# Two chunks' squares in one half-height tile each, and picked chunks of 30, in a factorisation-tower kernel

## The chip, the cores and the metric

The kernel runs on one core of a Trainium2 chip. The metric is the device time of one execution in microseconds (us); lower is better. The engines are TensorE (PE in the profile, PEld for its weight loads), VectorE (DVE), ScalarE (ACT), GpSimd (POOL) and SyncE (SP).

## The reference, cut to what matters

512 samples each look up 39 rows of 16 numbers in 39 tables. Two layers of pairwise products with learned contractions follow, then a small three-layer network.

```python
e = stack([tbl_f[ids[:, f]] for f in range(39)], axis=1)        # 512 x 39 x 16
z0 = einsum('bid,bjd->bdij', e, e).reshape(B, D, 39 * 39)       # products of features
cur0 = relu(einsum('bdk,kl->bld', z0, W0))                      # 128 outputs
next_h, direct0 = split(cur0, 2, axis=1)                        # 64 and 64
z1 = einsum('bid,bjd->bdij', e, next_h).reshape(B, D, 39 * 64)
cur1 = relu(einsum('bdk,kl->bld', z1, W1))                      # 128 outputs
z = sum(concatenate([direct0, cur1], axis=1), axis=-1)          # 192 numbers a sample
h = concatenate([z, dense_ctx], axis=1)
y = relu(relu(h @ W_top1 + b1) @ W_top2 + b2) @ W_top3
```

## The kernel before

The samples are cut into 17 chunks (`SIZES`, L21): one of 18, fifteen of 32, one of 14. A chunk of n samples is a tile of 16 n columns, at most 512. `x` holds for each of the 128 partitions five features (`POS`, chosen by `BLOCKS`, L44 to L53), so that every pair of features meets on some partition.

First layer of a chunk (`contract0`, L288): VectorE multiplies pairs of the five features into a ring of four product buffers (`prod`, `RING`); TensorE contracts them in seven tiles (`TILES0`). Six of the tiles come from three units of two full 128-row products (`PAIRS0`, L492). The seventh is a unit of its own, made by two half-height multiplications: the squares of the fifth feature on partitions 0 to 63 (L498), and the first feature by the fifth on 64 to 127 (L500). Second layer (`contract1`, L300): ten units of two tiles each, `x` by `h`, where `h` is the first 64 outputs of the first layer, spread over the partitions by four DMAs of ScalarE's queue (L432). So a chunk has 27 tiles, and every fp32 tile is two TensorE instructions in the profile, each with its weight load. TensorE takes its instructions in the order written: the first layer of chunk c+1 stands within the second layer of chunk c, ahead of unit `L0_AT[c]` (L66). The accumulators are two PSUM banks for each layer, by the parity of the chunk.

Chunks 0 to 3 are "picked" (`PICKED`): GpSimd gathers their rows into `e`, in three groups of 39 partitions, 11 gathers (6 for chunk 0) of one DMA each (L250), and TensorE places them on the partitions by matmuls with a 0/1 matrix (`pick`, L343 to L355); ScalarE copies the result into `x` (L459). From chunk 4 on SyncE stores the gathered rows to DRAM (`x_pair`, L229, L232), and GpSimd loads them for two chunks at once, position by position, by five indirect DMAs (`load_pair`, L255 to L265), in the order 0, 1, 2, 3, 4. A chunk of 32 needs 10 gathers: 30 samples lie in the three groups, and two in a tail on ten further partitions. GpSimd issues gathers and loads in one fixed order: all of chunks 0 to 5 and four gathers of chunk 6, then the first pair's load, then 20 gathers, the next pair's load, and so on.

The small network (L312 to L341) runs for the first 498 samples within the last chunk, and for the last 14 behind it. Its last matmul (L338) has one weight column.

Of the kernel before, what the change touches and what calls it, by code (L numbers as in the profile page):

```python
# [6 lines left out]
ALU = mybir.AluOpType  # L7
# [5 lines left out]
P = 128  # L13
F = 39
# [14 lines left out]
PICKED = 4  # L29
GATHERS = [6, 11, 11, 11] + [10] * 12 + [5]  # L30
IDS = sum(GATHERS)
# [12 lines left out]
BLOCKS = (  # L44
    "fil1ua259Bh4qznxm6eDs7gv0ko8y3bAtdpwrcjCu0ts1b2768z3xBow4enlq5AgkC9drivjapfcDhmy"
    "6450rzw1Cbl2dhkoq3sBxu7iv8njAaD9epmycftgy0Azs1djg2nu3p45wmf6eq7Ccvit9DrlxakbBho8"
    "3021hlu4D5n6fvtBre8wm9Akiasdy7bqjxpocgCzc9613Cx2yeBsj4f5ziptA7lorvuh8makwq0bngDd"
    "0qprjc284d3yDwxe5vostl6Bg7kzn9fuAa1ibmCh9807qhjf3Agp4yx5slC2d6ow1tzaeuvrkbDBcinm"
    "0mondDv2zb3eglAhr5y76juCtws8i4f9Bqaxpkc10hige147aqAw2Bx3tmrosk6Dj8Cfpbn9ylvzduc5"
    "0ljkB1qntAc537p4vdmfgrz629xhs8iaDoCbueywyB1v52mquo3idkz7rDf6txg89Cahn0pblwjcsAe4"  # L50
    "df0exb851wsrn27ktC4uA6ph39ozjyBmagilqcvDvx0who1ruagkf2n34b9A5tjDeqiy6sB7pdCm8zlc"
    "0abclsp1mgej2iyAvC3n4oxf9u5kB6wht7zqdD8rh1ekq2topB836a04iArCn5dxDy7mjvgu9wlfszbc"
)  # L53
POS = 5
REST = POS - 1
HALF = P // 2
V = 8
# [3 lines left out]
PAIRS0 = [[(0, 1), (0, 2)], [(1, 2), (1, 3)], [(3, 0), (3, 2)]]  # L61
U0 = len(PAIRS0) + 1
U1 = POS * HB // 2
TILES0 = 2 * U0 - 1
TILES1 = POS * HB
L0_AT = [5, 0, 3, 4] + [3] * (CH - 5)  # L66
AHEAD = 4
ES = 3
WARM_UP = 11
RING = 4  # L70
XS = 2
# [8 lines left out]
def tower(nc, ids, table_starts, x_index, x_row, h_row, row_key, dense_t, table, w0a, w0b, w1, wt1, b1, wt2, b2, wt3, out):  # L80
    with ExitStack() as ctx:
# [89 lines left out]


        def unit0(c, k):
            return k if c == 0 else U0 + (c - 1) * (U0 + U1) + L0_AT[c - 1] + k

        def unit1(c, k):
            return U0 + c * (U0 + U1) + k + (U0 if c + 1 < CH and k >= L0_AT[c] else 0)

# [3 lines left out]
        def x_at(c):  # L182
            return x[:, c // 2 % XS, :, pair_at(c):pair_at(c) + WIDTHS[c]]
# [11 lines left out]
        def loaded_of(m):  # L195
            return 16 * (m // XS)
# [90 lines left out]
        def _(pe):  # L287
            def contract0(c, k):  # L288
                if k == 0 and c >= 2:
                    pe.wait_ge(h_ready, c - 1)  # L290
                u = unit0(c, k)
                pe.wait_ge(prod_ready, u + 1)
                for n in range(2 if k < U0 - 1 else 1):
                    t = 2 * k + n
                    ins = nc.tensor.matmul(acc0[c % 2][:, 0:WIDTHS[c]], w0_sum[:, t, :],  # L295
                                           prod[:, u % RING, n, 0:WIDTHS[c]],
                                           start=(t == 0), stop=(t == TILES0 - 1))
                ins.then_inc(contracted, 1)

# [63 lines left out]
            pe.wait_ge(w0_ready, 1)  # L363
            for k in range(U0):
                contract0(0, k)
            pe.wait_ge(x_ready[0], POS)
# [6 lines left out]
            for c in range(CH):  # L373
                if c == 2:
                    pick(3)
                for k in range(U1):
                    if c + 1 < CH and k == L0_AT[c]:
# [3 lines left out]
                        for k0 in range(U0):  # L381
                            contract0(c + 1, k0)
                    contract1(c, k)
# [21 lines left out]
        def _(act):  # L405
# [4 lines left out]
            def take_h(c):  # L410
                act.wait_ge(contracted, unit0(c, U0 - 1) + 1)
                if c >= 2:
# [63 lines left out]
        def _(dve):  # L476
            def room(u):
                if u >= RING:
                    dve.wait_ge(contracted, u - RING + 1)

            def product0(c, k):
                for a in ((0, 1, 2), (3,), (), (REST,))[k]:
                    if c < PICKED:
                        dve.wait_ge(x_ready[c], a + 1)
                    elif c % 2 == 0:
                        dve.wait_ge(x_in[c // 2 % XS][a], loaded_of(c // 2))
                u = unit0(c, k)
                room(u)
                if k < U0 - 1:
                    (own, first), (_, second) = PAIRS0[k]  # L490
                    others = x_at(c)[:, first:second + 1:second - first, :]
                    nc.vector.tensor_tensor(  # L492
                        prod[:, u % RING, :, 0:WIDTHS[c]],
                        x_at(c)[:, own, :].unsqueeze(1).broadcast_to([P, 2, WIDTHS[c]]), others,
                        ALU.mult).then_inc(prod_ready, 1)
                else:
                    rest = x_at(c)[:, REST, :]
                    nc.vector.tensor_tensor(prod[0:HALF, u % RING, 0, 0:WIDTHS[c]], rest[0:HALF, :],  # L498
                                            rest[0:HALF, :], ALU.mult)
                    nc.vector.tensor_tensor(prod[HALF:P, u % RING, 0, 0:WIDTHS[c]], x_at(c)[HALF:P, 0, :],  # L500
                                            rest[HALF:P, :], ALU.mult).then_inc(prod_ready, 1)

# [29 lines left out]
            for n in range(PARTS):  # L532
# [4 lines left out]
                                    ALU.add).then_inc(w0_ready, 1)  # L537
            for k in range(U0):
                product0(0, k)
            dve.wait_ge(h_row_in, 16)  # L540
            nc.vector.tensor_scalar(pick_h[:, :, :], h_row_sb[:, :, :], key_sb[:, PARTS:], None,
                                    ALU.is_equal).then_inc(picks_ready, 1)
            for c in range(CH):
                for k in range(U1):
                    if c + 1 < CH and k == L0_AT[c]:
                        for k0 in range(U0):
                            product0(c + 1, k0)
# [10 lines left out]


def layer0_rows(rows):  # L560

    ij = np.full((P, TILES0), F * F)
    ji = np.full((P, TILES0), F * F)
    pairs = [[pair] * P for pair in sum(PAIRS0, [])] + [[(REST, REST)] * HALF + [(0, REST)] * HALF]
    taken = set()
    for t in range(TILES0):
        for p in range(P):
            a, b = pairs[t][p]
            i, j = rows[p, a], rows[p, b]
            if max(i, j) < F and frozenset((i, j)) not in taken:  # L570
                taken.add(frozenset((i, j)))
                ij[p, t] = i * F + j
                ji[p, t] = j * F + i if i != j else F * F
    assert len(taken) == F * (F + 1) // 2
    return ij, ji
# [82 lines left out]
```

## Time and profile before

| | before |
|---|---|
| median of 3 runs | 434.63 us (434.5 to 435.18) |
| the profiled execution | 432.95 us |
| its span, first to last instruction | 431.1 us |
| PE busy | 422.3 us (98%) |
| DVE busy | 299.3 us (69%) |
| POOL busy | 253.6 us (59%) |
| ACT busy | 39.7 us (9%) |
| mean granted TensorE clock | 0.998 |

All times within the execution count from the start of its span. Matmuls overlap their neighbours' ends, and these ends are modelled, so the distance from start to start is what one costs.

### The profile page before, as it was taken

The numbers are of one execution on the slowest core, as the hardware profiler recorded it, in microseconds if no ns is written. First come the engines' busy times: TensorE is split into PE (matmuls) and PEld (weight loads), VectorE is DVE, ScalarE is ACT, GpSimd is POOL, SyncE is SP. The second block draws the span as 40 slices with busy tenths as digits, with TensorE's granted clock in tenths as the row PEclk, the third lists the DMA queues.
The fourth block names the chain that finished last, engine by engine and source line by source line (L and its number), as shares of the span: only waits on it lengthen the run. The fifth ranks groups of instructions, "written<-read, shape, count | busy, mean of one in ns | idle before, by whom it ended". The sixth has DMA issues, their size and how long they took to land.

```text
span 431.1 us, 3201 instructions
## 1 busy us (share of the span) xinstructions
PE 422.3 (98%) x1140; PEld 207.1 (48%) x1140; DVE 299.3 (69%) x297; ACT 39.7 (9%) x73; POOL 253.6 (59%) x205
## 2 busy tenths in 40 slices
PE   8999699999999999999999999999999999999998
PEld 3675544644444444444444444444444444445655
DVE  3337197486878787878778787877778877868500
ACT  1231300300000000000000000000000000000023
POOL 5878778788888788788868885888540015000000
PEclk9999999999999999999999999999999999999999
DMA  4631533139152916380448225650765052412000
GB/s 135 184 67 12 97 42 68 14 42 275 51 103 80 265 23 110 121 225 14 78 114 212 64 26 133 208 103 5 140 217 97 0 93 59 74 24 43 0 1 2
DMA packets 24214, 39.03 MB, mean 91 GB/s; under 512 B 6345, under 2 KB 11653, under 8 KB 24070
## 3 DMA queue, kind: packets, MB, share of 16 engines
q10 hardware_dynamic: 9648, 17.19, 20.1%
q0 software_dynamic: 9808, 17.66, 15.3%
q1 hardware_dynamic: 4742, 3.98, 3.3%
q8 instruction: 9, 0.15, 0.1%
q14 instruction: 7, 0.06, 0.0%
HBM read 21.62 MB, written 1.00 MB: 52 GB/s over the span
## 4 chain that ended last, share of the span: by engine, by line
PE 88%; POOL 7%; issue 2%; DMA 2%; ACT 0%; DVE 0%
PE acc L307 62%; PE acc L295 20%; POOL e L250 7%; PE h_ps L354 2%; PE acc L329 2%; PE h_ps L319 2%; DMA e<-table,rows_sb 1%; DMA starts_sb<-table_starts 1%; PE acc L338 0%; POOL rows_sb L269 0%; ACT x L459 0%; DVE zin_b L524 0%; ACT cur L440 0%; ACT h_sb L451 0%; ACT y_sb L454 0%
## 5 line engine op out<-in xcount | busy, mean ns | idle before, releaser
L307 PE MATMUL acc<-prod,w_sb 128*128 128x512 f32 (+2 forms) x680 | 278.4, 567 | 0.4 <-DVE prod L511 0.4
L511 DVE TENSOR_TENSOR prod<-x,h 128x1024 f32<-128x1024 f32 (+2 forms) x170 | 195.0, 1161 | 57.9 <-PE acc L307 29.9
L250 POOL DMA_INDIRECT e<-table,rows_sb x164 | 204.3, 1246 | 49.9 <-issue 49.1
L307 PEld LDWEIGHTS acc<-prod,w_sb 128*128 128x128 f32 x680 | 128.9, 190 | 148.0 <-issue 144.9
L295 PE MATMUL acc<-prod,w_sum 128*128 128x512 f32 (+2 forms) x238 | 99.2, 568 | 1.5 <-ACT x L459 1.4
L492 DVE TENSOR_TENSOR prod<-x 128x1024 f32<-128x1024 f32 (+2 forms) x51 | 58.5, 1162 | 42.1 <-ACT x L459 24.0
L261 POOL DMA_INDIRECT x<-x_pair,index_sb x35 | 48.4, 1382 | 56.4 <-DVE prod L511 39.1
L295 PEld LDWEIGHTS acc<-prod,w_sum 128*128 128x128 f32 x238 | 45.0, 190 | 52.5 <-issue 49.8
L440 ACT ACTIVATE cur<-acc 128x512 f32<-128x512 f32 (+2 forms) x17 | 9.7, 572 | 180.7 <-PE acc L307 175.3
L419 ACT ACTIVATE h_direct<-acc 128x512 f32<-128x512 f32 (+2 forms) x17 | 9.7, 572 | 162.3 <-PE acc L295 155.9
L524 DVE TENSOR_REDUCE zin_b<-cur 128x32 f32<-128x512 f32 (+2 forms) x17 | 11.0, 649 | 11.4 <-ACT cur L440 11.4
L354 PE MATMUL h_ps<-e,pick_x 128*128 128x176 f32 (+2 forms) x102 | 14.8, 302 | 2.7 <-DMA e<-table,rows_sb 2.7
L354 PEld LDWEIGHTS h_ps<-e,pick_x 128*128 128x128 f32 x102 | 14.2, 190 | 4.3 <-DMA e<-table,rows_sb 3.1
L498 DVE TENSOR_TENSOR prod<-x 64x512 f32<-64x512 f32 (+2 forms) x17 | 11.1, 651 | 7.5 <-PE acc L307 7.5
L360 PE MATMUL acc<-zeros 128*128 128x512 f32 x22 | 11.9, 708 | 1.5 <-DVE zeros L528 1.5
L518 DVE TENSOR_REDUCE zin_a<-h_direct 64x32 f32<-64x512 f32 (+2 forms) x17 | 11.1, 651 | 0.5
L500 DVE TENSOR_TENSOR prod<-x 64x512 f32<-64x512 f32 (+2 forms) x17 | 11.2, 658 | 0.2
L459 ACT ACTIVATE x<-h_ps 128x512 f32<-128x512 f32 (+1 forms) x17 | 9.4, 553 | 17.0 <-PE h_ps L354 17.0
L329 PE MATMUL acc<-h_sb,wt_sb 128*128 128x498 f32 (+1 forms) x32 | 8.8, 421 | 0.0
L360 PEld LDWEIGHTS acc<-zeros 128*128 128x128 f32 x22 | 4.9, 230 | 7.6 <-issue 6.2
L329 PEld LDWEIGHTS acc<-h_sb,wt_sb 128*128 128x128 f32 x32 | 4.9, 191 | 3.2 <-issue 3.2
L533 DVE TENSOR_SCALAR pick_x<-x_row_sb,key_sb 128x640 f32<-128x640 f32 x3 | 1.6, 589 | 5.8 <-DMA key_sb<-row_key 5.8
(26 smaller groups left out, 40.6 us busy)
## 6 DMA issues: line engine op xcount, KB each, us to landing
h<-h_direct ACTq DMA_DIRECT2D x60, 256.0 KB, 5.9
e<-table,rows_sb POOLq DMA_INDIRECT x164, 3.1
w_sb<-w SPq DMA_DIRECT2D x1, 1280.0 KB, 8.7
x_pair<-e SPq DMA_DIRECT2D x36, 24.4 KB
x<-x_pair,index_sb POOLq DMA_INDIRECT x35, 5.6
wt_sb<-wt SPq DMA_DIRECT2D x1, 512.0 KB, 7.5
w_ij<-w0a ACTq DMA_DIRECT2D x1, 448.0 KB, 5.0
w_ji<-w0b ACTq DMA_DIRECT2D x1, 448.0 KB, 6.4
```

The costliest lines, as they stand in the source:

```text
L250: pool.indirect_dma_start(out=e[:, c % ES, k * D:(k + 1) * D], out_offset=None, in_=table, in_offset=bass.IndirectOffsetOnAxis(ap=rows_sb[ ...
L261: pool.indirect_dma_start(out=x[:, m % XS, a, 0:sum(WIDTHS[c] for c in chunks)], out_offset=None, in_=x_pair[m][0:F, :], in_offset=bass.In ...
L295: ins = nc.tensor.matmul(acc0[c % 2][:, 0:WIDTHS[c]], w0_sum[:, t, :], prod[:, u % RING, n, 0:WIDTHS[c]], start=(t == 0), stop=(t == TILES ...
L307: ins = nc.tensor.matmul(acc1[c % 2][:, 0:WIDTHS[c]], w1_sb[:, t, :], prod[:, u % RING, n, 0:WIDTHS[c]], start=(t == 0), stop=(t == TILES1 ...
L329: ins = nc.tensor.matmul(h2_ps[m][:, lo:hi], wt2_sb[:, k, m * P:(m + 1) * P], h1_sb[:, k, lo:hi], start=(k == 0), stop=(k == M1 - 1))
L354: ins = nc.tensor.matmul(x_ps[c][a][:, first:first + width], pick_x[:, r, a, :], e[:, c % ES, 0:width], start=True, stop=True)
L360: nc.tensor.matmul(warm_ps[:, :], zeros[:, 0:P], zeros[:, :], start=True, stop=True)
L492: nc.vector.tensor_tensor(prod[:, u % RING, :, 0:WIDTHS[c]], x_at(c)[:, own, :].unsqueeze(1).broadcast_to([P, 2, WIDTHS[c]]), others, ALU. ...
L498: nc.vector.tensor_tensor(prod[0:HALF, u % RING, 0, 0:WIDTHS[c]], rest[0:HALF, :], rest[0:HALF, :], ALU.mult)
L500: nc.vector.tensor_tensor(prod[HALF:P, u % RING, 0, 0:WIDTHS[c]], x_at(c)[HALF:P, 0, :], rest[HALF:P, :], ALU.mult).then_inc(prod_ready, 1)
L511: nc.vector.tensor_tensor(prod[:, u % RING, :, 0:WIDTHS[c]], x_at(c)[:, a, :].unsqueeze(1).broadcast_to([P, 2, WIDTHS[c]]), h[:, c % 2, 2 ...
L518: nc.vector.tensor_reduce(zin_a[NF1:P, FIRST[c]:FIRST[c] + SIZES[c]], h_direct[NF1:P, c % 2, 0:WIDTHS[c]].rearrange("p (b d) -> p b d", d= ...
```

## The change

Features are arranged anew over the partitions (`BLOCKS`), and the spare places are filled with real features (`FILL`), so that all pairs of unlike features lie in the six full tiles, and the fifth feature takes all 39 values within partitions 0 to 63 and again within 64 to 127. The seventh tile is therefore only the squares of the fifth feature, over 64 rows; even chunks use the lower half, odd ones the upper (`half_of`).

From chunk 4 to 15 the first layers of an even chunk and of the odd one behind it stand together (`BEHIND`), within the odd chunk before them: first one unit of squares for both (two half-height multiplications, two matmuls of 64 rows into different banks), then three units for each chunk. Chunks 0 to 3 and 16 stay alone, with their squares last. `take_h` of both chunks of a pair follows on ScalarE.

Chunk sizes become 18, three of 30, twelve of 32, one of 20; picked chunks then take 10 gathers and no more than 160 columns for each group, the last takes 7.

```diff
-SIZES = [18] + [32] * 15 + [14]
+SIZES = [18] + [30] * 3 + [32] * 12 + [20]
-GATHERS = [6, 11, 11, 11] + [10] * 12 + [5]
+GATHERS = [6] + [10] * 15 + [7]
-U0 = len(PAIRS0) + 1
+U0 = len(PAIRS0)
+SQUARES = 2 * U0
+TILES0 = SQUARES + 1
+BEHIND = [(1,), (2,), (3,)] + [(c + 1, c + 2) if c % 2 else () for c in range(PICKED - 1, CH - 2)] + [(CH - 1,), ()]
+L0_AT = [5, 0, 3, 4] + [3] * (CH - 4)
...
+        def half_of(c):
+            return slice(HALF, P) if c % 2 else slice(0, HALF)
...
-            def contract0(c, k):
-                if k == 0 and c >= 2:
-                    pe.wait_ge(h_ready, c - 1)
+            def contract0(group):
+                both = len(group) > 1
+                if group[0] >= 2:
+                    pe.wait_ge(h_ready, group[-1] - 1)
...
+                def squares():
+                    u = squares_unit(group)
+                    pe.wait_ge(prod_ready, u + 1)
+                    for c in group:
+                        ins = nc.tensor.matmul(acc0[c % 2][:, 0:WIDTHS[c]], w0_sum[half_of(c), SQUARES, :],
+                                               prod[half_of(c), u % RING, 0, 0:WIDTHS[c]],
+                                               start=both, stop=not both)
+                    ins.then_inc(contracted, 1)
+
+                if both:
+                    squares()
+                for c in group:
+                    for k in range(U0):
+                        products(c, k)
+                if not both:
+                    squares()
...
-                if c + 1 < CH:
-                    if c + 1 < PICKED:
-                        take_x(c + 1)
-                    take_h(c + 1)
-                else:
+                for n in BEHIND[c]:
+                    if n < PICKED:
+                        take_x(n)
+                    take_h(n)
+                if c + 1 == CH:
...
+            def square(group):
+                for c in group:
+                    need_x(c, REST)
+                u = squares_unit(group)
+                room(u)
+                for c in group:
+                    rest = x_at(c)[half_of(c), REST, :]
+                    ins = nc.vector.tensor_tensor(prod[half_of(c), u % RING, 0, 0:WIDTHS[c]], rest, rest, ALU.mult)
+                ins.then_inc(prod_ready, 1)
```

## Rows read from the trace of the kernel before

**Rows 1.** The page: span, and busy time of each engine.
```profile
span 431.1 us, 3201 instructions
PE 422.3 (98%) x1140; PEld 207.1 (48%) x1140; DVE 299.3 (69%) x297; ACT 39.7 (9%) x73; POOL 253.6 (59%) x205
```
**Rows 2.** The chain that ended last: start us, length us, what held it.
```profile
41.58 6.41 DMA e<-table,rows_sb
48.04 4.62 PE h_ps L354 x30
...
347.20 17.17 PE acc L307 x40
364.37 6.01 PE acc L295 x14
...
387.54 2.65 PE acc L295 x14
```
**Rows 3.** Timeline of PE, early chunks: start us, length us, line, tiles, count.
```profile
21.19 2.18 PE L370 MATMUL h_ps<-h_direct,pick_h 128*128 128x288 f32 x8 [0.59 <-ACT h_direct L419]
...
40.35 5.01 PE L307 MATMUL acc<-prod,w_sb 128*128 128x288 f32 x20
48.04 4.61 PE L354 MATMUL h_ps<-e,pick_x 128*128 128x176 f32 x30 [2.67 <-DMA e<-table,rows_sb]
...
92.11 19.05 PE L307 MATMUL acc<-prod,w_sb 128*128 128x512 f32 x44
111.00 6.17 PE L295 MATMUL acc<-prod,w_sum 128*128 128x512 f32 x14
```
**Rows 4.** Groups by line and shape: busy us, mean ns, idle before.
```profile
L295 PE MATMUL acc<-prod,w_sum 128*128 128x512 f32 x210 | 92.8, 593 | 1.4 <-ACT x L459 1.4
L498 DVE TENSOR_TENSOR prod<-x 64x512 f32<-64x512 f32 x15 | 10.2, 683 | 6.3 <-PE acc L307 6.3
```
**Rows 5.** Timeline around the one-column matmuls of L338, in short windows.
```profile
422.02 0.35 PE L307 MATMUL acc<-prod,w_sb 128*128 128x224 f32 x1
422.31 1.83 PE L338 MATMUL acc<-h_sb,wt_sb 128*1 128x498 f32 x4
...
424.07 0.46 PE L307 MATMUL acc<-prod,w_sb 128*128 128x224 f32 x1
424.07 0.30 PEld L307 LDWEIGHTS acc<-prod,w_sb 128*128 128x128 f32 x2 [0.84 <-issue]
424.36 0.73 PE L307 MATMUL acc<-prod,w_sb 128*128 128x224 f32 x3
```
**Rows 6.** Timeline of POOL: gathers (L250), loads of the first two pairs (L261).
```profile
12.54 0.96 POOL L250 DMA_INDIRECT e<-table,rows_sb  x1 [0.27 <-POOL rows_sb L269]
...
38.57 1.15 POOL L250 DMA_INDIRECT e<-table,rows_sb  x1 [0.30 <-issue]
...
95.12 0.95 POOL L261 DMA_INDIRECT x<-x_pair,index_sb  x1 [0.30 <-issue]
...
101.59 1.35 POOL L261 DMA_INDIRECT x<-x_pair,index_sb  x1 [0.31 <-issue]
...
141.46 0.96 POOL L261 DMA_INDIRECT x<-x_pair,index_sb  x1 [0.30 <-issue]
```
**Rows 7.** DMA issues, us to landing: at 38.57; at 101.59; all of L261.
```profile
e<-table,rows_sb POOLq DMA_INDIRECT x1, 2.5
...
x<-x_pair,index_sb POOLq DMA_INDIRECT x1, 8.9
...
DMA to landing us min/median/max: 2.8/5.6/11.0
```
**Rows 8.** Timeline without PE: chunk 3's spread of h, chunk 4's first products.
```profile
92.94 5.42 ACTq L432 DMA_DIRECT2D h<-h_direct  x4
...
108.14 3.50 DVE L492 TENSOR_TENSOR prod<-x 128x1024 f32<-128x1024 f32 x3 [1.99 <-DMA x<-x_pair,index_sb]
```
**Rows 9.** One stretch: us, busy of PE, PEld, DVE, ACT, POOL; PEclk; DMA share; GB/s.
```profile
46.00:48.00 2.00, 0.00 (x0) 0.00 (x0) 0.00 (x0) 0.41 (x1) 1.70 (x2) 1.00 0.77 194
```

More of the change, by code:

```diff
@@ L363, in _ @@
             pe.wait_ge(w0_ready, 1)
-            for k in range(U0):
-                contract0(0, k)
+            contract0((0,))
             pe.wait_ge(x_ready[0], POS)
@@ L380, in _ @@
                             pe.wait_ge(x_ready[c + 1], POS)
-                        for k0 in range(U0):
-                            contract0(c + 1, k0)
+                        contract0(BEHIND[c])
                     contract1(c, k)
@@ L487, in product0 @@
+            def product0(c, k):
+                for a in ((0, 1, 2), (3,), ())[k]:
+                    need_x(c, a)
                 u = unit0(c, k)
                 room(u)
[L489 to L501, printed above, removed]
+                (own, first), (_, second) = PAIRS0[k]
+                others = x_at(c)[:, first:second + 1:second - first, :]
+                nc.vector.tensor_tensor(
+                    prod[:, u % RING, :, 0:WIDTHS[c]],
+                    x_at(c)[:, own, :].unsqueeze(1).broadcast_to([P, 2, WIDTHS[c]]), others,
+                    ALU.mult).then_inc(prod_ready, 1)
@@ new lines, in square, with products0 @@
+            def square(group):
[7 more added lines that the diff above has]
+                ins.then_inc(prod_ready, 1)
+            def products0(group):
+                if len(group) > 1:
+                    square(group)
+                for c in group:
+                    for k in range(U0):
+                        product0(c, k)
+                if len(group) == 1:
+                    square(group)
@@ L537, in _ @@
                                     ALU.add).then_inc(w0_ready, 1)
-            for k in range(U0):
-                product0(0, k)
+            products0((0,))
             dve.wait_ge(h_row_in, 16)
@@ L544, in _ @@
                 for k in range(U1):
-                    if c + 1 < CH and k == L0_AT[c]:
-                        for k0 in range(U0):
-                            product0(c + 1, k0)
+                    if k == L0_AT[c] and BEHIND[c]:
+                        products0(BEHIND[c])
                     product1(c, k)
@@ L557, in blocks, with filled @@
     return np.array([DIGITS.index(s) for s in BLOCKS]).reshape(P, POS)
+def filled(rows):
+    out = rows.copy()
+    for u, s in enumerate(FILL):
+        out[u * V:(u + 1) * V][rows[u * V:(u + 1) * V] == F] = DIGITS.index(s)
+    return out
 def layer0_rows(rows):
@@ L563, in layer0_rows @@
     ji = np.full((P, TILES0), F * F)
-    pairs = [[pair] * P for pair in sum(PAIRS0, [])] + [[(REST, REST)] * HALF + [(0, REST)] * HALF]
+    pairs = sum(PAIRS0, [])
     taken = set()
-    for t in range(TILES0):
+    for t in range(SQUARES):
         for p in range(P):
-            a, b = pairs[t][p]
-            i, j = rows[p, a], rows[p, b]
-            if max(i, j) < F and frozenset((i, j)) not in taken:
+            i, j = rows[p, pairs[t][0]], rows[p, pairs[t][1]]
+            if i != j and frozenset((i, j)) not in taken:
                 taken.add(frozenset((i, j)))
                 ij[p, t] = i * F + j
-                ji[p, t] = j * F + i if i != j else F * F
-    assert len(taken) == F * (F + 1) // 2
+                ji[p, t] = j * F + i
+    assert len(taken) == F * (F - 1) // 2
+    for half in (range(HALF), range(HALF, P)):
+        taken = set()
+        for p in half:
+            i = rows[p, REST]
+            if i not in taken:
+                taken.add(i)
+                ij[p, SQUARES] = i * F + i
+        assert len(taken) == F
     return ij, ji
@@ L627 @@
     w0 = with_zero_row(a["L0_rec_W0"])
-    ij, ji = layer0_rows(rows)
+    ij, ji = layer0_rows(filled(rows))
     tables = [a[f"tbl_{f}"] for f in range(F)]
@@ L633 @@
         "table_starts": by_gather(np.broadcast_to(starts, (B, F))),
-        "x_index": np.where(rows < F, rows, 0).astype(np.int32),
-        "x_row": np.where(rows < F, rows, 0).T.astype(np.float32)[None],
+        "x_index": filled(rows).astype(np.int32),
+        "x_row": filled(rows).T.astype(np.float32)[None],
         "h_row": (np.arange(HB)[:, None] * (P // V) + np.arange(P) // V).astype(np.float32)[None],
```

70 lines of the change are left out of this document (43 added, 27 removed).

## The prediction

> **What bounds the kernel now.** I read the page's busy times first: TensorE is busy for 422.3 of 431.1 us [rows 1], so only what shortens or delays its queue can move the end. The chain of waits says the same: from 48.04 us on it is matmuls alone, up to the last chunk's tail [rows 2]. Then the timeline of PE, for where it does stand: the one wait above 1 us before the end is 2.67 us ahead of chunk 2's picks, on a gather [rows 3]. Last GpSimd's timeline, because its queue sets when chunks can begin: it runs gathers without a break until the first pair's load [rows 6], and VectorE waited 1.99 us for that load [rows 8], which its lead over TensorE just covered.
>
> **What a matmul costs.** 40 instructions of 512 columns take 17.17 us, 429.2 ns each; 14 of 224 take 2.65 us, 189.3 ns each [rows 2]. That is 0.833 ns a column and 2.5 ns besides, so 402.6 ns at 480 columns, 269.3 at 320, and 13.3 ns less for 160 than for 176. A tile is two instructions: 210 records of L295 are 7 tiles of 15 chunks, twice [rows 4]. A chunk has 54.
>
> **Part 1: narrower early chunks, up to the first layer of chunk 4 (now at 111.00 us [rows 3]).** On TensorE's side:
> - Picks: 20 of the 30 instructions of each of three chunks go from 176 to 160 columns, 3 x 20 x 13.3 ns = -0.80 us.
> - Chunk 1 and chunk 2 (54 instructions each), chunk 3's first layer (14) and its first four units (16): 138 x 26.6 ns = -3.67 us.
> - The gather wait. Chunk 0's last 20 instructions (288 columns, 242.6 ns) begin at 40.35, so PE is free at 45.20 and starts the picks at 48.04: 2.84 us [rows 3]. The 28th gather is what it waits for, issued at 41.58 and landed 6.41 us later [rows 2]; after the change it is the 26th, now issued at 38.57 and landing in 2.5 us, at 41.1 [rows 6, 7]. PE comes there at about the same 45.2 as now, so even at 6.4 us of landing the wait is gone: -2.84 us.
> - The new half-height tiles: changing the array's tile shape. No row of before has a 64-row matmul, but L338's one-column matmuls change the shape of the tile too, and back [rows 5]. Going in, the last L307 starts at 422.02 and lasts 0.19 to the next start, but L338 starts at 422.31: 0.10 us late. Its four of 498 columns (417.5 ns) end at 423.98; L307 starts at 424.07, with its weight load beside it instead of ahead of it, and its second at 424.36 instead of 0.19 later: 0.09 + 0.10 us. The way in there loads one weight column; with 128 I take it to be like the way out, 0.195 us each way, 0.39 us a group of squares. The ends: nothing, if this kind of change needs none, and 0.71 us, if each way shows a whole weight load (0.19 us, [rows 1], 207.1 us by 1140 is 0.18) and a matmul's whole tail (0.593 less 0.429, [rows 4]). A change of shape has no way to give time back. Chunk 0 pays only the way in, since PE waits for ScalarE behind it [rows 3]; chunks 1 to 3 pay both: +1.37 us.
>
> Together -5.94: TensorE comes to chunk 4's first layer at 105.1 us.
>
> On the data's side: GpSimd's gathers from 12.54 to 95.12 are 57, 1.449 us each [rows 6]; three fewer put each load 4.35 us earlier, the last (position 4) at 97.2. The squares of a pair stand first, and they need position 4, which before was needed last. It landed in 8.9 us, crowded by chunk 3's spread of h, which began 2.2 us ahead of the loads [rows 7, 8]; the median of all such loads is 5.6 [rows 7]. The spread hangs on chunk 3's first layer, which moves about as far as the loads (picks -0.80, 80 instructions -2.13, the wait -2.84, three and a half shape changes +1.17: -4.6), so the crowding stays nearly whole: 8.9 would be 106.1, 5.6 would be 102.8. VectorE's two squares add 2 x 0.683 us [rows 4]: product ready at 104.2 to 107.5. I take 106.6, near the crowded end. So TensorE now waits for data, about 1.5 us, and chunk 4 starts at 106.6: -4.4 us (ends -5.9 and -3.5). The early shape changes lie within this wait. A wait of that length costs no clock by the profile: PE stood idle throughout 46 to 48 us at a granted clock of 1.00, its 2.4 GHz level [rows 9].
>
> **Part 2: the samples come back at the end.** Chunk 3's last 24 instructions: 24 x 26.6 ns = -0.64. The last chunk is 320 wide instead of 224: 54 x 80 ns = +4.32. In the network behind it, 36 instructions lose 5 ns, and ScalarE and VectorE take about 0.1 us more each for the last chunk: 0. So parts 1 and 2 give -4.4 - 0.64 + 4.32 = -0.7 us. What was saved early was mostly work moved.
>
> **Part 3: the squares in pairs.** Six pairs. Before, a pair's two seventh tiles are four instructions, 4 x 429.2 ns = 1.72 us. After, they are four of 64 rows, on different rows and into different banks. Bounds: none beside another, 1.72 us; the two chunks wholly beside each other, 0.86 us. In every PE timeline here instructions start in the order written, and the order is chunk a's first, a's second, b's first, b's second. a's second uses the rows of a's first and must follow it; b's first can stand beside a's second; b's second follows. That is three steps, 1.29 us, a saving of 0.43 a pair, and I take that. Against it 0.39 for the shape changes: -0.04 a pair, six pairs -0.24; the last chunk alone pays +0.39. Part 3 is +0.15 us.
>
> The Trainium skill ("TensorE: Matmul & The Clock Gate", Part 3, "Measured speedup vs the span model") gives a pack of tiles in different rows the time of one matmul and some 4 ns for each further one. No run here shows it; taken for a whole tile of two instructions it is the second rival below, and the same page's finding that matmuls keep their order in start and end ("The mechanism") is on the side of three steps.
>
> **What else moves, and its cover.** VectorE does one half-height product a chunk instead of two (L498, L500): 17 x 0.65 us less on an engine that is 69% busy [rows 1], worth nothing. `take_h` of the odd chunk of a pair waits on ScalarE until VectorE has made the last product of the running chunk; behind it in the queue stand its four spreads (5.4 us, [rows 8]) and `take_cur1`, whose matmuls end some three units, 5.2 us, later than VectorE's product; and the spread h is needed a chunk (17.2 us) later. It costs nothing; without that cover up to 1 us a pair. The pairs from the second on: chunk 5's third unit comes 43 us after chunk 4's start, about 150; the load's position 4, issued at 141.5 before [rows 6] and 4.35 earlier now, lands by 148 even at 11.0 us, the longest of any [rows 7]. Covered by 1 us, later pairs by more.
>
> **Sum.** -0.7 + 0.15 = -0.55 us. The profiled execution of 432.95 becomes 432.4. It lies 1.68 below the median of the runs; the same step from the median is 434.63 - 0.55 = 434.1 us.
>
> **Rivals.**
> 1. No overlap (slower; the change doesn't do what it says): the 64-row matmuls run one after another, and six pairs pay only the shape change. Speaks for it: no row shows two matmuls at once. Against: rows and banks are apart. -0.7 + 7 x 0.39 = +2.0: 436.7 us. It decides as soon as a pair saves less than about 0.2 us.
> 2. Full overlap: b's two beside a's two, 0.86 saved a pair: -0.7 + 6 x (0.39 - 0.86) + 0.39 = -3.1: 431.5 us. Against it the order of the instructions.
> 3. The first pair's data come early: the spread no longer crowds the loads, TensorE is not held, chunk 4 starts at 105.1. Another -1.5: 432.5 us. For it the median load's 5.6 us; against, that spread and load move together.
>
> **How the numbers follow.** The forecast 0.52, rival 1 0.24, rival 2 0.10, rival 3 0.14. The forecast's own range is wide beside its distance from nothing: free shape changes would take 2.7 us off it (431.4), 0.71 a group would add 2.2 (436.3), the data at 107.5 another 0.9. About 0.2% (0.87 us) is what a measurement of this kernel can tell from none. Within the forecast I give faster, same, slower 0.35, 0.50, 0.15; rival 1 0, 0.2, 0.8; rivals 2 and 3 0.95, 0.05, 0. Sum: faster 0.41, same 0.32, slower 0.27. The range goes from just below rival 2 to just above rival 1: 431.0 to 437.0; the forecast's own is 432.4 to 435.6.
>
> **What would show it.** In the timeline of PE the starts of the four squares' instructions in a pair: 0, 0.43, 0.43 and 0.86 us for three steps; 0, 0.43, 0.86, 1.29 for rival 1; two starts together at 0 for rival 2. The first full-height matmul behind them some 0.1 us late with its weight load beside it, for the shape change. No wait on a gather ahead of chunk 2's picks. Chunk 4's first layer at about 106.6 us, with VectorE's square waiting for an `x` load until about 105 and PE for VectorE; at 105.1 without a wait for rival 3. A last chunk 4.3 us longer. Waits of PE for h, or a wait of several us at a later pair, would show that I have the cover wrong.

## The result, and the profile after

The changed kernel takes 429.99 us in the median, the kernel before 434.63 in the same rounds; the ratio is 0.991 (95% interval 0.9885 to 0.9939). One of its seven runs, of 435.32 us at a granted clock of 0.991, was in a slower state; the ratio leaves it out, and the median of the other six is 429.57 us. Two further measurements, on two chips, gave 0.994 (0.9918 to 0.9963) and 0.991 (0.9885 to 0.9937). By these ratios it is faster by 0.6 to 0.9%, 2.6 to 4 us, where 0.5 us was forecast, and its time lies 1.0 us below the range. The profiled execution took 429.08 us against 432.95, 3.9 us less. Between the medians lie 4.6 us because the profiled execution of before was 1.68 us below its median and that of after 0.91 below.

The page of after, in the form of [rows 1]:

```profile
span 427.2 us, 3177 instructions
PE 419.7 (98%) x1140; PEld 202.7 (47%) x1140; DVE 289.3 (68%) x280; ACT 39.1 (9%) x73; POOL 260.4 (61%) x204
```

TensorE is as full as before; its queue has become shorter. Where, shows the chain that ended last (start us, length us), which answers to [rows 2]; L335 are the squares, L326 the product tiles of the first layer, L355 the second layer:

```profile
105.73 1.13 PE acc L335 x4
106.90 10.57 PE acc L326 x24
...
149.44 1.06 PE acc L335 x4
150.50 10.50 PE acc L326 x24
...
378.89 3.23 PE acc L326 x12
382.12 0.73 PE acc L335 x2
382.85 17.60 PE acc L355 x48
```

A pair's whole first layer is 1.06 + 10.50 = 11.56 us, where two chunks took 2 x 6.01 = 12.02 [rows 2]: 0.46 us less a pair, not the 0.04 of the prediction. Chunk 4's first layer starts at 105.73 instead of 111.00 [rows 3]. The last chunk's starts at 378.73 instead of 387.38, by the timelines of PE of before and of after:

```profile
387.38 2.81 PE L295 MATMUL acc<-prod,w_sum 128*128 128x224 f32 x14
```

```profile
378.73 1.51 PE L326 MATMUL acc<-prod,w_sum 128*128 128x320 f32 x5
```

With these two points the span falls into three stages:

| stage | before | after | difference | predicted |
|---|---|---|---|---|
| start to chunk 4's first layer | 111.00 | 105.73 | -5.27 | -4.4 |
| to the last chunk's first layer | 276.38 | 273.00 | -3.38 | -0.88 |
| to the end of the span | 43.72 | 48.47 | +4.75 | +4.71 |
| sum | 431.1 | 427.2 | -3.90 | -0.57 |

(The prediction rounds its sum to -0.55.) The second stage's miss is 2.5 us: six pairs by 0.42. The first stage's is 0.9. The third was right to 0.04 us.

In the first stage the wait ahead of chunk 2's picks [rows 3] is gone, and the wait for position 4 is there, as forecast. The timeline of after (PE twice, POOL's last load of the pair, VectorE, PE; in brackets the idle time before and what ended it):

```profile
39.63 5.12 PE L355 MATMUL acc<-prod,w_sb 128*128 128x288 f32 x20
44.59 4.24 PE L402 MATMUL h_ps<-e,pick_x 128*128 128x160 f32 x30
...
97.23 1.50 POOL L289 DMA_INDIRECT x<-x_pair,index_sb  x1 [0.31 <-issue]
...
104.20 1.39 DVE L552 TENSOR_TENSOR prod<-x 64x512 f32<-64x512 f32 x2 [4.36 <-DMA x<-x_pair,index_sb]
...
105.73 1.13 PE L335 MATMUL acc<-prod,w_sum 64*128 64x512 f32 x4 [1.21 <-DVE prod L552]
```

The load was issued at 97.23 (97.2 in the prediction) and was there after 6.94 us, between the median load's 5.6 and the crowded 8.9 [rows 7]. In the two further profiled executions of the changed kernel it took 7.8 and 7.6 us, and chunk 4 started at 106.74 and 106.90, where the prediction has 106.6.

Now the four squares of the second pair. These are PE's instructions in the timeline of after, seen through short windows, some of a few nanoseconds: each line lists what was under way in its window (start of the first, length, count), in order of the windows.

```profile
148.85 0.59 PE L355 MATMUL acc<-prod,w_sb 128*128 128x512 f32 x1
149.37 0.69 PE L335 MATMUL acc<-prod,w_sum 64*128 64x512 f32 x1
...
149.37 0.70 PE L335 MATMUL acc<-prod,w_sum 64*128 64x512 f32 x2
...
149.37 1.12 PE L335 MATMUL acc<-prod,w_sum 64*128 64x512 f32 x3
...
150.43 1.55 PE L326 MATMUL acc<-prod,w_sum 128*128 128x512 f32 x3
```

The first line's matmul lets its successor start at 148.85 + 0.43 = 149.28; the squares start at 149.37, 0.09 late. The second of them has begun before 149.38, the third not before 149.895, and the first full-height tile follows at 150.43. So there are two steps of two instructions, not three steps: 149.37 to 149.90 and 149.90 to 150.43. This is the second rival's picture. The first step is 0.53 long instead of 0.43. The last line holds the way back: three full-height instructions take 1.55 us there, where three at the usual distance take 2 x 0.43 + 0.59 = 1.45, so the step behind 150.43 is 0.53 again. The weight loads of the same stretch (PEld) go with it:

```profile
148.42 0.19 PEld L355 LDWEIGHTS acc<-prod,w_sb 128*128 128x128 f32 x1 [0.24 <-issue]
149.37 0.30 PEld L335 LDWEIGHTS acc<-prod,w_sum 64*128 64x128 f32 x4 [0.76 <-issue]
150.43 0.30 PEld L326 LDWEIGHTS acc<-prod,w_sum 128*128 128x128 f32 x2 [0.76 <-issue]
```

The weights of the full-height matmul of 148.85 are loaded one matmul ahead, at 148.42. At both changes of shape the first load begins with the first matmul behind the change, at 149.37 and at 150.43.

### The profile page after: what moved, and what is told of

It reads as the page before. It is cut to its first block, busy times and chain, and to the rows that moved or that the text cites. A ratio compares the mean times of both kernels' runs of the same rounds, so it can differ in the third digit from the quotient of the medians.

```text
span 427.2 us, 3177 instructions
## 1 busy us (share of the span) xinstructions
PE 419.7 (98%) x1140; PEld 202.7 (47%) x1140; DVE 289.3 (68%) x280; ACT 39.1 (9%) x73; POOL 260.4 (61%) x204
## 4 chain that ended last, share of the span: by engine, by line
PE 74%; POOL 17%; issue 5%; DMA 2%; DVE 0%; ACT 0%; DVEq 0%; POOLq 0%
PE acc L355 53%; POOL e L278 16%; PE acc L326 16%; PE acc L377 2%; PE h_ps L367 2%; PE acc L335 2%; DMA x<-x_pair,index_sb 2%; POOL x L289 1%; DMA starts_sb<-table_starts 1%; PE acc L386 0%; POOL rows_sb L297 0%; DVE prod L552 0%; DVE zin_b L585 0%; ACT cur L486 0%; ACT h_sb L497 0%
## 5 line engine op out<-in xcount | busy, mean ns | idle before, releaser
L355 PE MATMUL acc<-prod,w_sb 128*128 128x512 f32 (+3 forms) x680 | 277.8, 568 | 0.5 <-DVE prod L572 0.5
L572 DVE TENSOR_TENSOR prod<-x,h 128x1024 f32<-128x1024 f32 (+3 forms) x170 | 196.7, 1161 | 69.8 <-PE acc L355 51.9
L355 PEld LDWEIGHTS acc<-prod,w_sb 128*128 128x128 f32 x680 | 128.7, 190 | 148.5 <-issue 142.2
L326 PE MATMUL acc<-prod,w_sum 128*128 128x512 f32 (+3 forms) x204 | 85.1, 572 | 1.5 <-ACT x L505 1.3
L540 DVE TENSOR_TENSOR prod<-x 128x1024 f32<-128x1024 f32 (+3 forms) x51 | 57.8, 1160 | 34.9 <-ACT x L505 20.1
L326 PEld LDWEIGHTS acc<-prod,w_sum 128*128 128x128 f32 x204 | 38.0, 190 | 46.9 <-issue 42.9
L486 ACT ACTIVATE cur<-acc 128x512 f32<-128x512 f32 (+3 forms) x17 | 9.7, 572 | 204.8 <-PE acc L355 196.6
L585 DVE TENSOR_REDUCE zin_b<-cur 128x32 f32<-128x512 f32 (+3 forms) x17 | 11.0, 647 | 12.5 <-ACT cur L486 12.5
L552 DVE TENSOR_TENSOR prod<-x 64x512 f32<-64x512 f32 (+3 forms) x17 | 11.2, 657 | 8.3 <-DMA x<-x_pair,index_sb 5.5
L402 PE MATMUL h_ps<-e,pick_x 128*128 128x160 f32 (+1 forms) x102 | 13.9, 293 | 0.0
L335 PE MATMUL acc<-prod,w_sum 64*128 64x512 f32 (+3 forms) x34 | 11.5, 615 | 1.2 <-DVE prod L552 1.2
L579 DVE TENSOR_REDUCE zin_a<-h_direct 64x32 f32<-64x512 f32 (+3 forms) x17 | 11.1, 651 | 0.5
L335 PEld LDWEIGHTS acc<-prod,w_sum 64*128 64x128 f32 x34 | 3.3, 185 | 8.7 <-issue 6.6
```

Of the source, the lines that this page charges most:

```text
L335: ins = nc.tensor.matmul(acc0[c % 2][:, 0:WIDTHS[c]], w0_sum[half_of(c), SQUARES, :], prod[half_of(c), u % RING, 0, 0:WIDTHS[c]], start=bo ...
L355: ins = nc.tensor.matmul(acc1[c % 2][:, 0:WIDTHS[c]], w1_sb[:, t, :], prod[:, u % RING, n, 0:WIDTHS[c]], start=(t == 0), stop=(t == TILES1 ...
L402: ins = nc.tensor.matmul(x_ps[c][a][:, first:first + width], pick_x[:, r, a, :], e[:, c % ES, 0:width], start=True, stop=True)
L540: nc.vector.tensor_tensor(prod[:, u % RING, :, 0:WIDTHS[c]], x_at(c)[:, own, :].unsqueeze(1).broadcast_to([P, 2, WIDTHS[c]]), others, ALU. ...
L552: ins = nc.vector.tensor_tensor(prod[half_of(c), u % RING, 0, 0:WIDTHS[c]], rest, rest, ALU.mult)
L572: nc.vector.tensor_tensor(prod[:, u % RING, :, 0:WIDTHS[c]], x_at(c)[:, a, :].unsqueeze(1).broadcast_to([P, 2, WIDTHS[c]]), h[:, c % 2, 2 ...
```

## The experiments

All ratios are to the kernel before, timed beside on the same chip. The changed kernel ran beside only some of the versions, and its own ratio was 0.991, 0.994 and 0.991. The differences given for the first three versions take 0.991; by 0.994 they would be 1.2 us smaller.

**Are two steps side by side what the pairs gain?** In this version both chunks use the same rows.

```diff
 def half_of(c):
-    return slice(HALF, P) if c % 2 else slice(0, HALF)
+    return slice(0, HALF)
...
-    for c in group:                      # both in PE's and in VectorE's squares
-        ... prod[half_of(c), u % RING, 0, 0:WIDTHS[c]]
+    for n, c in enumerate(group):
+        ... prod[half_of(c), u % RING, n, 0:WIDTHS[c]]
```

> The changed kernel, but both chunks of a pair take their squares on partitions 0 to 63 (two slots of one product buffer), so that their matmuls use the same rows. Theory A (in the changed kernel two matmuls of a pair on different rows run at the same time, two steps of 0.43 us instead of four): the four now follow one another, a pair's squares and six product tiles take 12.4 us instead of 11.56, six pairs +5.1 us: about 4.3 to 5.2 us slower than the changed kernel. Rival (the overlap is worth nothing, the gain is in the chunk sizes and the wait ahead of chunk 4): no difference. Rival (three steps, as predicted, the rest hidden): +2.6 us.

Measured: 1.0044 (1.0018 to 1.0071), 1.3% or 5.7 us slower than the changed kernel's 0.991, and 5.8 us by the spans of the profiled executions (433.0 and 427.2). The chain of waits of this version shows where:

```profile
150.97 1.91 PE acc L335 x4
152.88 10.50 PE acc L326 x24
```

A pair takes 12.41 us instead of 11.56: 0.85 us are two of four instructions, and six pairs make 5.1 of the 5.8; chunk 4 starts 0.8 us later (106.55). Same rows, one after another; other rows, side by side. Both versions write to two banks, so the part of the banks is not tested. A pair gains the 0.86 us of two instructions, less what the change of shape costs.

**What does the change of shape cost?** Here the squares are full-height again, with the pairs left as they are; the two slots of the version above stay.

```diff
-    return slice(HALF, P) if c % 2 else slice(0, HALF)
+    return slice(0, P)
...
-    for half in (range(HALF), range(HALF, P)):      # rows that carry weights of the squares
+    for half in (range(HALF),):
```

> The changed kernel, but every squares tile is 128 rows high again, the weights in the lower half only (the same result); a pair's two tiles follow one another, and the array's tile never changes its shape. Theory A with the shape change at 0.39 us a group: a pair gains 0.39 and loses 0.86, six pairs +2.8, the last chunk -0.39: 2.4 us slower than the changed kernel; and 2.7 us faster than the kernel with both squares on the same rows. Rival (a change of shape costs nothing): 5.1 us slower than the changed kernel, equal to the one with the same rows. The first squares behind a second layer should start 0.43 us behind the last matmul, not 0.52.

Measured: 0.9973 (0.9938 to 1.0007), 0.6% or 2.6 us slower than the changed kernel; forecast 2.4, but the runs in the ratio lay between 430.7 and 435.2 us (for one reason see below), so that this nearness is in part luck. The cost itself is read from the chain of waits:

```profile
153.70 1.72 PE acc L335 x4
155.41 10.30 PE acc L326 x24
```

12.02 us a pair, four steps of 0.43 and nothing besides. The version with the same rows has 12.41, so the change of shape, there and back, costs 0.39 us, just as read from L338's one-column matmuls in the trace of before [rows 5]. The rival (free) is out.

This version's profiled execution shows something else. Its TensorE, with no shape changes to slow it, came to chunk 4 earlier and waited 4.93 us for the loads. The timeline of PE, and busy times by stretch (us, PE, PEld, DVE, ACT, POOL, granted clock, DMA share, GB/s):

```profile
107.89 3.53 PE L335 MATMUL acc<-prod,w_sum 128*128 128x512 f32 x4 [4.93 <-DVE prod L552]
```

```profile
104.00:106.00 2.00, 0.00 (x0) 0.00 (x0) 0.00 (x0) 0.00 (x0) 1.70 (x2) 1.00 0.67 255
...
108.00:109.00 1.00, 1.00 (x2) 0.48 (x3) 1.00 (x2) 0.00 (x0) 0.70 (x2) 0.50 0.17 22
...
111.00:112.00 1.00, 1.00 (x3) 0.38 (x2) 0.69 (x2) 0.00 (x0) 0.86 (x1) 0.97 0.09 8
```

Behind that wait the granted clock is 0.50, the level of 1.2 GHz, and the four squares take 3.53 us instead of 1.72. So a wait here can cost 1.8 us more than its length; after waits of 1.2 to 2.0 us in the changed kernel the clock stayed at 1.00, and so it did during and after the 2.67 us in the kernel before [rows 9]. By its span this execution is 6.2 us longer than the changed kernel's (433.4 and 427.2): 2.2 us are chunk 4's later start, and the other 4.0 are, within 0.2, the 1.8 of the clock and the 2.4 that were forecast for the six pairs and the last chunk.

**What are the chunk sizes worth?** Once the changed kernel with the old ones, once the kernel before with the new ones (the same edit the other way round).

```diff
-SIZES = [18] + [30] * 3 + [32] * 12 + [20]      # in the changed kernel
+SIZES = [18] + [32] * 15 + [14]
-GATHERS = [6] + [10] * 15 + [7]
+GATHERS = [6, 11, 11, 11] + [10] * 12 + [5]
```

> The changed kernel with the chunk sizes and gathers of before (18, fifteen of 32, 14). What the prediction said of the sizes (the early gain is mostly work moved to the last chunk, -0.7 us in all): about 0.7 us slower than the changed kernel. By the changed kernel's trace (chunk 4's first layer at 105.7 us instead of 111.0): the loads of the first pair return to 95.1 to 102, position 4 lands at about 110 and the squares are ready at 112; chunk 4 starts at 112.2 instead of 105.7, +6.5, the rest of chunk 3 +0.6, the last chunk -4.3: 2.8 us slower, and the wait ahead of chunk 2's picks is back.

Measured: 0.9952 (0.9924 to 0.9981), 431.46 us in the median: 1.7 us slower than the changed kernel by the ratios, 2.4 by the spans (429.6 and 427.2). Chunk 4 starts at 111.86 instead of 105.73:

```profile
111.86 1.13 PE L335 MATMUL acc<-prod,w_sum 64*128 64x512 f32 x4 [1.06 <-DVE prod L552]
```

These are 6.1 us, and the rest of chunk 3 costs 0.6 more; the smaller last chunk gives 4.3 back. By the spans this is more than the 0.7 of the prediction and less than the 2.8 expected here.

> The kernel before with the new chunk sizes and gathers alone: no pairs, no 64-row matmuls. Positions 0 to 2 of the first pair are needed first, not position 4. Theory (the first pair's wait is set by position 4, and the sizes are worth what they take from the gather wait and the picks): chunk 4's first layer is bound by TensorE, at 103.6 to 104.3 us instead of 111.0, and then +3.7 us: 3.0 to 3.6 us faster than before, so that pairs and half-height tiles together are worth under 1 us in the changed kernel. What the prediction said of the sizes: 0.7 us faster than before.

Measured, twice: 0.9915 (0.9889 to 0.994) and 0.9924 (0.9895 to 0.9953), medians 430.73 and 431.4. For the second time the changed kernel ran beside it:

> The changed kernel beside the next three on one chip: 0.991 to 0.994 of the kernel before.

> The new chunk sizes alone, beside the changed kernel on one chip. By the two traces (chunk 4's first layer 0.5 us earlier, six pairs without their 0.46 us, the last chunk 0.39 us shorter): 1.9 us slower than the changed kernel, 0.995 to 0.997 of before. Rival (what the runs of two calls gave, 0.9915 and 0.9912: pairs and half-height tiles are worth nothing over the sizes): equal to the changed kernel.

There the medians were 430.08 and 431.40, the ratios 0.991 and 0.992 with intervals that overlap. So the sizes alone bring some 3 of the 4 us; pairs and half-height tiles add some 1.3 us by the medians, which these intervals cannot tell from nothing. Three profiled executions at the same mean clock (0.998) can be set side by side: the span is 431.1 us before, 429.2 with the sizes alone, 427.2 after. The second step, 2.0 us, is about six pairs by 0.46, less the 0.39 of the last chunk and the 0.5 by which chunk 4 starts earlier with the sizes alone. The first measurement of the sizes alone is 2.9 us below the kernel before by the medians (430.73 and 433.60) and 3.7 by the ratio, near the 3.0 to 3.6 of the theory. Its reason failed all the same: chunk 4 was not bound by TensorE. From the timelines of PE of the two executions:

```profile
105.23 6.25 PE L295 MATMUL acc<-prod,w_sum 128*128 128x512 f32 x14 [2.34 <-DVE prod L492]
```

```profile
106.74 7.94 PE L295 MATMUL acc<-prod,w_sum 128*128 128x512 f32 x14 [3.81 <-DVE prod L492]
```

The loads are late here too, and in the second the granted clock falls (0.50 from 108 to 110 us; 7.94 us for what takes 6.25). Why they are late, shows the first execution's timeline of SyncE's queue, ScalarE's queue and POOL, ahead of the loads:

```profile
85.82 5.10 ACTq L432 DMA_DIRECT2D h<-h_direct  x4
86.12 2.23 SPq L229 DMA_DIRECT2D x_pair<-e  x3
...
88.40 2.14 SPq L232 DMA_DIRECT2D x_pair<-e  x1
...
94.88 0.94 POOL L261 DMA_INDIRECT x<-x_pair,index_sb  x1 [4.46 <-DVE prod L511]
```

and the same of the changed kernel:

```profile
85.84 1.13 SPq L257 DMA_DIRECT2D x_pair<-e  x3
87.01 0.79 SPq L260 DMA_DIRECT2D x_pair<-e  x1
87.25 5.27 ACTq L478 DMA_DIRECT2D h<-h_direct  x4
...
90.74 1.31 POOL L289 DMA_INDIRECT x<-x_pair,index_sb  x1 [0.30 <-issue]
```

Chunk 5's stores to DRAM and chunk 3's spread of h come at the same time. Where the stores go first, they are issued in 1.9 us, and POOL loads without a wait in all three profiled executions of the changed kernel; in four executions of versions below it stood about 2 us on the stores even so. Where the spread has begun 0.3 us before, the stores take 4.4 us and POOL stands 4.5 us (the profile puts the wait to VectorE, which had long been done with chunk 1; the second execution's trace puts it to the stores, 5.13 us). TensorE reaches chunk 3's spread earlier when no change of shape holds it, at 85.8 to 85.9 us in the three executions without half-height tiles instead of 87.25 to 87.85 in the three of the changed kernel, and in all three without them the spread is ahead of the stores. The front alone doesn't decide it: the stores hang on chunk 5's gathers, and one version further below had the stores first in one execution and the spread in another.

**Can the wait ahead of chunk 4 go?** The changed kernel was run once more beside these:

> The changed kernel once more, beside the next three on one chip: 0.991 of the kernel before.

It gave 0.994 (0.9918 to 0.9963), a wait of 1.95 us, and chunk 4 at 106.74:

```profile
106.74 1.13 PE L335 MATMUL acc<-prod,w_sum 64*128 64x512 f32 x4 [1.95 <-DVE prod L552]
```

First, position 4 loaded first:

```diff
-                for a in range(POS):
+                for a in (REST, 0, 1, 2, 3):
                     pool.indirect_dma_start(
```

> The changed kernel with the five loads of a pair in the order position 4, 0, 1, 2, 3. Theory B (the first pair's wait of PE, 1.2 us in the changed kernel, comes from the squares standing first while position 4 lands last): position 4 now lands some 6.5 us earlier, the wait goes, chunk 4's first layer starts when TensorE is free, at 104.3 us instead of 105.7: 1.2 to 1.5 us faster than the changed kernel, in its span. Rival (the wait is for the loads as a whole, and moves to the product tiles, which need positions 0 to 2 and 3): the squares start at 104.3, a wait of 1 us or more stands behind them, and the time is the same.

Measured: 0.9897 (0.9864 to 0.9929), 428.82 us; chunk 4 at 105.19 with no wait of PE, 1.55 us earlier:

```profile
105.19 1.13 PE L335 MATMUL acc<-prod,w_sum 64*128 64x512 f32 x4
```

Then the pair's first layers later in chunk 3:

```diff
-L0_AT = [5, 0, 3, 4] + [3] * (CH - 4)
+L0_AT = [5, 0, 3, 6] + [3] * (CH - 4)
```

> The changed kernel with the first pair's first layers ahead of unit 6 of chunk 3 instead of unit 4 (L0_AT), 3.2 us of chunk 3's work that can be done in the wait. Theory B: the wait goes whole, chunk 4's second layer starts 1.2 to 1.5 us earlier, the time is 1.2 to 1.5 us less than the changed kernel's. Rival (the h of chunk 4, which now is made 3.2 us nearer to its use, comes late): a wait ahead of chunk 4's second layer of 1 us or more, no gain.

Measured: 0.9891 (0.9863 to 0.9918), 428.81 us, no wait of PE. Each is some 0.4 to 0.5% below the changed kernel on the same chip, 1.4 us by the medians, as expected. The intervals overlap or touch the changed kernel's, which begins at 0.9918, so it is the traces that decide: the wait is for position 4, and other work can fill it. In both profiled executions the granted clock fell to 0.50 while the small matmuls at the end still ran, and the stretch from the last chunk's `cur1` copy to the end took 6.6 and 7.0 us instead of the 6.2 of the changed kernel beside them.

**Single chunks with full-height squares** (in the version with the later group; a further weight tile whose upper half is zero):

```diff
+            if len(group_of[c]) == 1:
+                return slice(0, P)
...
-    w0_sum[half_of(c), SQUARES, :]
+    w0_sum[half_of(c), SQUARES + (0 if both else 1), :]
```

> The same with the five single chunks' squares on all 128 rows, by a further weight tile whose upper half is zero: only pairs change the tile's shape. Theory: 0.39 us for each change of shape there and back, now with no wait ahead of chunk 4 to hide the four early ones: 1.4 us in front of chunk 4 and 0.39 in the last chunk, 1.6 to 1.8 us faster than with the later group alone, about 3 us faster than the changed kernel. Rival (a half-height tile of one chunk costs as much as a full one): equal to the later group alone.

Measured: 0.9897 (0.986 to 0.9933), 429.03 us: no gain in the median. The chain of waits shows the gain where it was expected, in the last chunk: this version first, then the later group alone.

```profile
380.23 0.54 PE acc L337 x2
380.77 17.40 PE acc L358 x48
```

```profile
381.20 0.73 PE acc L335 x2
381.93 17.60 PE acc L355 x48
```

That is 17.94 against 18.33 us, 0.39 less for one shape change there and back. Chunk 4's squares start 1.0 us earlier (107.17 and 108.13), of the 1.4 expected. But the runs of this version lay between 426.3 and 430.8. It was run again, beside one with position 4 loaded first as well:

> The later group with full-height squares in single chunks, once more: by its profile (424.9 us of span against 428.3) 3.4 us faster than the changed kernel; by its first runs 1 to 2 us.

> The same with position 4 loaded first as well. Theory B's wait is already covered by the later group in its profile, so nothing more there; if the later group leaves a wait for the loads in other executions, which would make its times spread over 4 us, this kernel's times spread less and its median is 1 us or more below it. Rival (the spread has another cause): equal to the later group with full-height single chunks, the same spread.

Measured: 0.9855 (0.9816 to 0.9894), 427.78 us, from 426.4 to 431.2, 2.3 us below the changed kernel's median of 430.08, between the two expectations; with position 4 first 0.9821 (0.9795 to 0.9847), 426.70 us, from 425.9 to 426.7, 1.1 us less, as the theory had it. The timelines of PE at chunk 4, of the former and of the latter:

```profile
107.72 1.13 PE L337 MATMUL acc<-prod,w_sum 64*128 64x512 f32 x4 [1.31 <-DVE prod L555]
```

```profile
106.66 1.13 PE L337 MATMUL acc<-prod,w_sum 64*128 64x512 f32 x4
```

The former's profiled execution (428.73 us) has the spread ahead of the stores (86.12 and 86.57), POOL stands 4.5 us, and the loads are late even for the later group; the earlier one of the same program (426.79 us) had the stores first (85.57, the spread at 86.94). With position 4 first TensorE doesn't wait, and the five runs lie within 0.8 us; but this profiled execution too had the stores first (85.26), so no trace shows position 4 first behind an early spread. This version is 1.8% faster than the kernel before and 0.8% faster than the changed one. That the collision of spread and stores is behind all of the scatter of the times is not shown: only profiled executions can be looked into.

**Which two run side by side?** Widths of 512 and 480 in a pair tell the halves apart.

```diff
-SIZES = [18] + [30] * 3 + [32] * 12 + [20]
+SIZES = [18] + [30] * 3 + [32, 30] * 6 + [32]
...
-GATHERS = [6] + [10] * 15 + [7]
+GATHERS = [6] + [10] * 16
```

> The changed kernel with chunks of 32 and 30 in each pair (the last chunk is 32 then), so that the trace tells the two halves apart: 512 columns on rows 0 to 63, 480 on rows 64 to 127. In the program the order is 512, 512, 480, 480. Theory A: TensorE starts the 480 of the second chunk beside the 512 of the first, ahead of the first chunk's second instruction: starts 512 and 480 together, then, 0.5 us later, 512 and 480 together. Rival (the two instructions of one tile run at once): 512 and 512 together, then 480 and 480.

Measured in one execution. Groups of PE by shape in three windows (147.500 to 147.524, 147.524 to 147.530 and 148.030 to 148.045 us); each lists what is under way or not yet ended in the record:

```profile
L335 PE MATMUL acc<-prod,w_sum 64*128 64x512 f32 x1 | 0.7, 693 | 0.0
L355 PE MATMUL acc<-prod,w_sb 128*128 128x480 f32 x1 | 0.6, 566 | 0.0
...
L335 PE MATMUL acc<-prod,w_sum 64*128 64x480 f32 x1 | 0.7, 667 | 0.0
...
L335 PE MATMUL acc<-prod,w_sum 64*128 64x480 f32 x2 | 1.1, 615 | 0.0
L335 PE MATMUL acc<-prod,w_sum 64*128 64x512 f32 x1 | 0.7, 693 | 0.0
```

First the 512 of chunk a has begun; a few nanoseconds later the 480 of chunk b, although a's second instruction stands between them in the program. In the third window b's second has begun and a's second has not: it follows by 148.06. So b's instructions do not wait for a's: theory A holds, and the order of the program, which the same-rows version kept, did not hold between instructions on different rows.

**How far ahead?** Each squares matmul of a pair in two column halves, eight instructions, a's four ahead of b's four.

> The changed kernel with each squares matmul of a pair in two column halves: eight instructions of 256 columns (about 0.216 us each) in the order a, a, a, a, b, b, b, b. Theory C (TensorE takes up whatever stands for rows that are free, several instructions ahead): four steps of two at once, the four take as long as before: squares and six product tiles together 11.6 to 11.8 us. Rival (it looks one or two matmuls ahead): a's first ones run alone, six to seven steps: 12.0 to 12.3 us. Rival (none): eight steps, 12.4 us or more.

The chain of waits:

```profile
287.98 1.07 PE acc L337 x8
289.05 10.50 PE acc L326 x24
```

11.57 us, as with four instructions (one execution). In the second pair two begin at 150.20, some 14 ns apart, and the further steps begin at 150.52, 150.74 and 150.95. As instructions on the same rows follow one another in the same-rows version, the second of these is b's first, ahead of three matmuls of a. The theory's four steps of two hold.

## Why the prediction was wrong

**The step that failed** is part 3's order: "a's second uses the rows of a's first and must follow it; b's first can stand beside a's second", three steps, 0.43 us saved a pair. It rested on the observation that every instruction in the traces starts in the order written, which the section on the kernel before has as a plain sentence too. All of these used all the rows, so they could not show what happens on different rows; I took a sample without such a case for a rule. The two-width version shows b starting ahead of a's second. The saving is 0.86 - 0.39 = 0.47 a pair (measured 0.46), and six pairs give 2.8 us instead of 0.24. The second rival had mechanism and price (-3.1 us, 431.5 us from the median), and I gave it 0.10 on the strength of the order.

The Trainium skill ("TensorE: Matmul & The Clock Gate", Part 3) says both: the span of a pack is one matmul and a few nanoseconds, "Measured speedup vs the span model", and here the two matmuls of a step start 7 ns apart and last as one; and that matmuls keep the program's order in start and end, "The mechanism", which the two-width version contradicts for matmuls on different rows. Here the measurement decides. The prediction weighed the second above the first.

**Part 1, TensorE's side**: right. The wait on the gather is gone, and PE reached chunk 4 at about 104.5 (its 1.21 us of waiting before 105.73), against 105.1; chunk 0's last instructions already began 0.7 us earlier than in the profiled execution of before (39.63, [rows 3] 40.35). **The data's side**: the mechanism was right, the size off in the execution of the result. There the last load landed in 6.9 us instead of the 8 or so that 106.6 stands for; in the two further executions it took 7.8 and 7.6, with chunk 4 at 106.74 and 106.90. All three are within the ends given, and all three had the stores ahead of the spread. The sum for the spread was too small: it moved by 5.7 us (92.94 to 87.25), not by 4.6, and the loads began 3.5 us behind it instead of 2.2. The sum had counted 80 narrower instructions where 94 stand up to the end of chunk 3's first layer, and its +1.17 is three changes of shape, not three and a half. What I had not seen at all is that spread and stores can change places, as they did in the versions with a faster front.

**"What was saved early was mostly work moved"**: too low for the chunk sizes: -0.7 by the sum, -1.7 to -2.4 within the changed kernel, and alone about -3 by the medians and -2.0 by the spans. The early gain was mis-sized: with the new sizes chunk 4 starts 6.1 us earlier within the changed kernel and, in the kernel before, 5.8 and 4.3 us earlier in two executions, where the sum has 4.4.

**Part 2, the samples at the end**: +4.71, measured +4.75. **Shape changes**: 0.39 us a group from the one-column matmuls, measured 0.39 in two ways (a pair, the last chunk, each with and without the change of shape), with 128 weight columns where [rows 5] has one. The early ones were in fact hidden in the wait. **VectorE, `take_h`, later pairs**: no wait of PE at the later pairs, as costed.

**The range** ended at 431.0, just below the second rival from the median. It allowed for no second miss on the same side; -2.5 for the pairs and -0.9 for chunk 4's start came together.

## What to carry to other kernels

Two half-height matmuls on different rows and into different banks ran wholly beside each other here, also when up to three matmuls on the other rows stood ahead of them in the program; price them at one, and add 0.39 us for leaving the full-height shape and returning, so group them and leave single ones at full height. When a front gets faster, look at what its first big load needs first and load that first: the order of five DMAs was worth 1.4 us by the medians, about what pairs and half-height tiles were worth over the sizes (1.3). And before a rule is read off a trace, ask whether anything in that trace could have broken it.

## What was not expected of the hardware

- TensorE took up a matmul for free rows from behind three others on busy rows (eight of 256 columns, four steps), and started a second instruction of the later tile 20 ns ahead of the earlier tile's second.
- Behind a wait of 4.9 us, and behind one of 3.8, the granted clock fell to 0.50, TensorE's 1.2 GHz level, for some 3 us; the matmuls there took 1.7 to 1.8 us longer. Behind 2.7 us it stayed; among the small matmuls at the end it fell in some executions while they still ran.
- SyncE's four small stores take 1.9 us to issue ahead of ScalarE's spread of h (1 MB), and 4.4 to 5.0 us if that began 0.3 to 0.5 us before them (four executions); the loads behind them then stand 4.5 to 5.1 us.
